# A convolutional transformer layer with two head groups: the value product of the second group issued as one block per key tile

## The diff under test

In group 0 the two query halves stay where they were. In group 1 both halves follow the scores of head 1 (and the maximum or row behind them), and none stands after head 3.

```diff
@@ -1018,8 +1018,11 @@
                             row(n, row_after[g, t, j])
                         if (g, t, j) == (1, 0, HG - 1):
                             group_den(n, 0)
-                        if k and j % 2:
+                        if k and g == 0 and j % 2:
                             group_pv(n, *steps[k - 1], j // 2)
+                        if g == 1 and j == 1:
+                            for h in range(NHALF):
+                                group_pv(n, *steps[k - 1], h)
                 for moved in big_lo_moved:
                     pe.wait_ge(moved.sem, moved.at(n, 16))
                 big_scores(n, 0, 0)
```

## The program it belongs to

```python
qh = split_heads(sh @ wq.T)
kh = split_heads(enc @ wk.T)
vh = split_heads(enc @ wv.T)
scores = jnp.einsum('bhqd,bhkd->bhqk', qh, kh) / math.sqrt(hd)
probs = jax.nn.softmax(scores, axis=-1)
standard_out = jnp.einsum('bhqk,bhkd->bhqd', probs, vh)
...
for wqm, wkm, wvm in ((wq0, wk0, wv0), (wq1, wk1, wv1)):
    qm, km, vm = msh @ wqm.T, enc @ wkm.T, enc @ wvm.T
    sc = jnp.einsum('bqd,bkd->bqk', qm, km) / math.sqrt(qm.shape[-1])
    parts.append(jnp.einsum('bqk,bkd->bqd', jax.nn.softmax(sc, axis=-1), vm))
```

## Baseline

| what | us |
|---|---|
| median of 3 runs | 3861.27 |
| lowest and highest | 3854.22, 3862.51 |
| the profiled execution's own time | 3857.41 |
| its span in the trace | 3855.7 |
| PE busy in the span | 3342.4 (87%) |
| VectorE, GpSimd, ScalarE busy | 2404.2, 1501.2, 1399.1 |
| matmuls of `group_pv` (L931, 2048 of them) | 275.2 |

### Its profile

One profiled execution on the slowest core, in us unless ns is written; L12 is line 12 of the kernel. 1 busy time (PEld: TensorE's weight loads), 2 busy tenths in 40 slices (PEclk: granted clock), 3 DMA queues, 4 the chain that ended last, 5 costly groups with the idle time before them and its releaser, 6 DMA issues. The chain is left out here.

```text
span 3855.7 us, 40626 instructions
## 1 busy us (share of the span) xinstructions
PE 3342.4 (87%) x13808; PEld 1998.7 (52%) x13808; DVE 2404.2 (62%) x2102; ACT 1399.1 (36%) x1487; POOL 1501.2 (39%) x789
## 2 busy tenths in 40 slices
PE   4899899899998998998998996999999697487876
PEld 2444444444454454454454345777777586365654
DVE  2756666666666666666666634777777525366766
ACT  1452452442542542532533522222222122234343
POOL 1453462462562561651742632334333101133434
PEclk9999999999999999999999998999999898698988
DMA  2432433423423413513604501000000201101000
GB/s 89 105 98 72 108 84 92 102 72 99 106 57 99 115 48 99 132 32 101 151 10 105 141 11 46 22 22 24 30 33 11 103 1 63 64 11 44 22 33 33
DMA packets 70810, 259.49 MB, mean 67 GB/s; under 512 B 12384, under 2 KB 16480, under 8 KB 63200
## 3 DMA queue, kind: packets, MB, share of 16 engines
q1 hardware_dynamic: 54624, 173.23, 14.4%
q0 software_dynamic: 16000, 83.89, 10.5%
HBM read 48.15 MB, written 33.55 MB: 21 GB/s over the span
## 5 line engine op out<-in xcount | busy, mean ns | idle before, releaser
L1139 DVE TENSOR_REDUCE l_mcol<-l_slot 128x1 f32<-128x1024 f32 x640 | 769.6, 1222 | 445.1 <-PE l_slot L819 441.8
L679 ACT ACTIVATE l_probs<-l_slot 128x1024 f32<-128x1024 f32 x640 | 630.7, 1022 | 573.3 <-PE l_slot L819 301.1
L819 PE MATMUL l_slot<-l_stack 96*128 96x512 f32 (+2 forms) x2304 | 749.6, 449 | 84.6 <-ACT l_probs L679 52.3
L572 POOL TENSOR_TENSOR l_sums<-l_sums,l_probs 128x1024 f32<-128x1024 f32 x256 | 664.7, 2596 | 116.1 <-ACT l_probs L679 104.6
L819 PEld LDWEIGHTS l_slot<-l_stack 96*128 96x128 f32 (+2 forms) x2304 | 407.4, 196 | 503.3 <-ACT l_probs L679 194.8
L931 PE MATMUL l_out<-l_probs,l_v 128*32 128x512 f32 x2048 | 275.2, 613 | 0.0
L965 PE MATMUL l_slot<-l_stack 128*128 128x512 f32 x768 | 254.6, 439 | 0.0
L974 PE MATMUL l_out<-l_probs,l_v 128*128 128x512 f32 x512 | 241.6, 594 | 1.3 <-ACT l_probs L679 1.3
L572 POOL TENSOR_TENSOR l_sums<-l_probs 128x1024 f32<-128x1024 f32 x48 | 114.4, 2384 | 235.6 <-ACT l_probs L679 202.4
L2261 POOL TENSOR_TENSOR l_sum<-l_sum,l_probs 128x1024 f32<-128x1024 f32 x48 | 120.3, 2506 | 212.3 <-ACT l_probs_hi L2320 212.3
L591 POOL TENSOR_TENSOR l_qm_km<-l_qm_km,l_combined 128x1024 fp32r<-128x1024 f32 x32 | 75.3, 2353 | 321.8 <-ACT l_combined L726 321.8
(11 more groups left out here) (283 smaller groups left out, 6030.1 us busy)
## 6 DMA issues: line engine op xcount, KB each, us to landing
l_stack<-l_probs SPq DMA_DIRECT2D x384, 128.0 KB, 2.9
l_sums<-l_probs POOLq DMA_DIRECT2D x48, 1024.0 KB, 7.0
l_x<-x SPq DMA_DIRECT2D x32, 1024.0 KB, 5.0
l_sums<-l_probs POOLq DMA_DIRECT2D x48, 512.0 KB, 4.9
l_stack<-l_combined SPq DMA_DIRECT2D x16, 1024.0 KB, 5.8
l_stack<-l_qm_km SPq DMA_DIRECT2D x16, 1024.0 KB, 4.6
l_sums<-l_probs SPq DMA_DIRECT2D x8, 1024.0 KB, 5.0
l_combined<-x SPq DMA_DIRECT2D x8, 1024.0 KB, 6.0
```

Of the source, the lines that this page charges most:

```text
L572: pool.tensor_tensor(dst, dst if t > 1 else pr[:, tile_at[hd, 0] % RING], pr[:, tile_at[hd, t] % RING], ALU.add)\
L679: act.activation(pr[:, e % RING], slots.tile(f"s_{hd}_{t}")[:], ACT.Exp, scale=scale).then_inc(exped.sem, 1)
L819: mm = pe.matmul(out, l, r[:, h * HALF:(h + 1) * HALF], start=i == 0, stop=i == len(left) - 1)
L1139: dve.tensor_reduce(mcol[:, i, t:t + 1], slots.tile(job)[:], AX.X, ALU.max).then_inc(slots.free_sem(job), 1)
```

## A guess before measuring

TensorE was taken to bound the second head group; four plain steps at 0.7 us and three hand-overs at about 0.3 us gave 3.7 us an image, 30 us over 8 images: 3889 us, range 3866 to 3911.

## Measured

New time over old: 1.0086, so slower.

The changed kernel takes 3890.52 us, median of 4 runs (3889.80 to 3900.72), beside 3861.12 us for the kernel before (4 runs): 29.4 us more between the medians. The ratio of the means is 1.0086, with a 95% interval of 1.0065 to 1.0106, which is 25 to 41 us.

A forecast was written before the change was run, and what follows sets the result against it.

The forecast's parts named there:

- the slot rotation: Group 1: a score tile waits for the exponential of the tile two before it; predicted +0.7 us a step, saving included.
- TensorE sets the pace: In each image's second head group TensorE is busy 24.76 of 26 us, ScalarE 17.15; nothing absorbs a loss.
- One block saves 0.13 us of TensorE a step: Group 1's product with the values: both halves together take about 1.85 us, against 2 x 0.99 us apart.
- The next pair waits 0.3 us for the first slot and another 0.45 us for the second: Next step's first two score tiles, with only a maximum (1.60 us) ahead: step from 5.18 to about 5.86 us.
- Four plain steps at 0.7 us: Per image, in the second head group: four ordinary key-tile steps, each 0.7 us longer.
- three hand-overs at 0.3 us: Per image, the first tile (output-removal wait) and last two (third maximum): about 0.3 us each, estimated.
- The strongest way to the other side: Waits on other engines already free the slots; 0.13 us of 56 steps remains: 7 us faster, 3854 us; faster 0.12.

## Looking back

### Why the prediction was right, and where its sum was not

Forecast: slower, 3889 us; measured: 3890.5 us beside 3861.1 us before, 29.4 us more. **The main cause is the slot rotation.** TensorE writes the tiles into three PSUM slots in turn. With both query halves of the product in one block behind the second head's scores, only one maximum lies between the third and fourth score tiles and the next step's first two, so TensorE comes back to the slots before their exponentials are over. With VectorE's denominator add taken out of group 1 in both orders, the block alone costs 21.4 us (3830.2 to 3851.6 us), and a plain step goes from 5.18 to 5.74 us with the waits ended by ScalarE. In the changed kernel as it is, TensorE's waits in group 1 that end with an exponential rise from 38 to 102 over the eight images, and from 3.07 to 4.55 us an image. The mechanism was forecast; that the total came within 2 us is in part luck, as the places and sizes below show.

- *TensorE sets the pace, and what it loses there is lost.* Right where VectorE's add is gone: there the plain steps with the halves apart follow each other without a gap. With the add in place it holds only in part: before the change TensorE already waited 2.12 us ahead of the fourth key tile of the image looked at, for an exponential that the add held up.
- *One block saves 0.13 us of TensorE a step.* Right: the block takes 1.85 us start to start, two halves took 2 x 0.99. The Trainium skill, "TensorEngine Tiling (Array Packing)", section "Key Properties", says that a change of the tiling mode drains the array. The block has one such change into and out of 32-column tiles a step where there were two, and the saving agrees with that in its sign; no run here separates it from other causes.
- *The next pair waits 0.3 us for the first slot and another 0.45 us for the second; the step goes to about 5.86 us.* Nearly: with the add gone the first tile starts 0.27 us late and the second 0.39 us more (1.86 us in place of 1.59 and 0.92 us in place of 0.53), and the step is 5.73 to 5.84 us. The waits and the saving add up to 5.80 us (5.18 - 0.13 + 0.3 + 0.45), a rise of 0.62 us, so 5.86 and 0.7 us were a slip.
- *Four plain steps at 0.7 us and three hand-overs at 0.3 us, nothing else.* **This is the term that was mis-sized and incomplete.** With 0.62 us the sum would have been 27 us and not 30. Without VectorE's add, the four plain steps grow by 0.54 to 0.63 us (means of eight images) and the last three by 0.20 to 0.32 us, the first block comes 0.31 us sooner, and group 1 grows by 22.0 us over the eight images.

  In the kernel as it is, group 1 grows by about as much, from 56.1 to 59.1 us an image in the profiled executions (24.6 us over eight), but in other places: the four plain steps change by +0.54, -0.21, +1.18 and -0.09 us, and the next two, counted as small hand-overs, by +0.89 and +0.87 us (means of eight images). Nor is it all waiting: TensorE's idle time grows by 1.9 us an image, of which 1.5 us end with exponentials, and its busy time by 1.2 us; the granted clock of group 1 was 0.97 in seven of the eight images before the change and is 0.94 in six of them after it. Without the add, the idle time grows by 2.5 us and the clock stays full.

  The forecast had the add only as something that might hide the waits, and the clock not at all. Behind the block the add meets GpSimd's adds for longer (3.00 and 3.51 us in two steps where, the first add of the image aside, the slowest before the change was 2.73 us in the image looked at), the maximum that VectorE takes next is read late (TensorE idle for 0.52 us), and the clock falls to half, so that the next block takes 3.08 us in place of 1.92.
- *The strongest way to the other side: other waits leave the slots free in time.* Real for two of the four plain steps, which TensorE already spent in part waiting for VectorE's sake: they took 8.58 and 5.94 us before the change and take 8.37 and 5.85 us after it (means of eight images). The growth of the other steps outweighs it.

Whether exponentials are what is waited for was tested with half of each left out, beside the same add removed: the block's cost went from 21.4 to 13.2 us and no score tile of a plain step waited. What stayed is the same mechanism with another reader: the maximum in the third slot takes VectorE 1.23 us and TensorE comes for it 0.25 to 0.29 us early. The same halving with the add left in made the two orders alike (3871.3 and 3871.9 us), but there the order with the halves apart had got a wait of 1.13 us behind VectorE's add, so it proves less than it seems to.

The 8.0 us between 29.4 us (with the add) and 21.4 us (without) are not shown to come from the add: in the traces group 1 grows by 24.6 us with it and by 22.0 us without. What is left over lies outside group 1 as far as the traces show, and there one stretch, from the last denominators of an image to the first denominators of the next image's group 1, took 158.2 to 159.9 us before the change and 159.9 to 163.2 us after it, but 159.8 to 164.5 us with the add gone and the halves apart. What the lower clock alone costs stays open; no run holds the clock while the add waits. That the add is held up by GpSimd's adds is shown by timelines and by the add cut to 8 columns, not by a run that moves GpSimd's adds.

### What to carry to other kernels

Where tiles go round a few PSUM slots, other TensorE work between them is not only work: it is the time in which the readers empty the slots, and gathering it in one place starves the other places. So, before a merge, compare at each hand-over the work that stays between two writes of one slot with the reader's latency and length: here 1.60 us stood against exponentials that were over 1.9 and 2.9 us after the pair began. Here a merge that saved 0.13 us of TensorE a step brought waits of five times that (0.66 us), and any other engine's timing that moves along (here the VectorE add) is to be looked at too.

### What the runs showed of the hardware

- A VectorE `tensor_tensor` with both operands in SBUF waits while a GpSimd `tensor_tensor` runs: with 8 columns it took 0.16 us alone and 2.33 us when it started 0.39 us into a pair of GpSimd adds. The Trainium skill, "SBUF — State Buffer", section "Who interferes with whom", says that a VectorE instruction with two SBUF inputs contends with a GpSimd instruction that reads SBUF, and that the order of issue decides which of the two is blocked; the trace agrees. The same section says that `tensor_reduce` does not contend on trn2; the trace agrees here too: a reduction of 8 columns out of SBUF took 0.15 us each time, beside GpSimd's adds as well.
- So cutting the size of such an add is no way to take its wait away; an instruction with one operand was: 0.15 us in all 48 places of group 1.
- TensorE's clock fell to half without a long gap right ahead of it: in the changed kernel the granted clock was 0.93 in the 26 us of group 1, where it was 0.99 before. Waits of 0.26, 0.18 and 0.52 us stood ahead of the block that took 3.08 us. With the add gone, waits of 0.17 and 0.18 us in a plain step left the blocks at 1.92 us and the clock full, and so did one wait of 0.25 to 0.29 us in a plain step with the exponentials halved besides. What in the waits made the difference is not shown.
